# Token tiles of a layer norm and its projections: a second, column-wise copy of x in place of the transposes on TensorE

**Trace summary.** The page is one execution under the profiler, slowest core; times in us unless marked ns, Lnnn a source line. Parts: engine busy times, 40 slices in busy tenths (PEclk is TensorE's granted clock), DMA queues, the critical chain, the costliest instruction groups (busy, mean ns, idle before and its releaser), DMA issues. The chain is left out here.

```text
span 3474.8 us, 52328 instructions
## 1 busy us (share of the span) xinstructions
PE 3389.0 (98%) x19312; PEld 2384.8 (69%) x19312; DVE 2032.4 (58%) x3963; ACT 1373.2 (40%) x2618; POOL 1954.9 (56%) x611
## 2 busy tenths in 40 slices
PE   8999999699998999999999999999999999979999
PEld 6888888699998555555555555555555555538887
DVE  5444444322323887888787788778788877821111
ACT  2111111100000456666666666666666666650000
POOL 1212212111111489989898998989899998950000
PEclk9999999899998899999999999999999999989999
DMA  7454554444444202220220222022122202026555
GB/s 263 159 169 151 165 159 143 155 148 145 145 145 129 62 23 70 68 56 25 68 68 22 65 68 59 22 68 68 29 60 68 65 16 68 23 84 197 192 193 171
DMA packets 294579, 352.49 MB, mean 101 GB/s; under 512 B 52865, under 2 KB 206977, under 8 KB 294273
## 3 DMA queue, kind: packets, MB, share of 16 engines
q1 hardware_dynamic: 294400, 350.14, 33.1%
HBM read 202.22 MB, written 146.80 MB: 100 GB/s over the span
## 5 line engine op out<-in xcount | busy, mean ns | idle before, releaser
L887 POOL TENSOR_TENSOR p_probs<-p_probs 128x2048 f32<-128x2048 f32 (+3 forms) x474 | 1754.0, 3708 | 227.1 <-PE p_o L1012 174.5
L1069 DVE TENSOR_REDUCE p_mx<-p_sm 128x1 f32<-128x512 f32 (+3 forms) x2240 | 1365.1, 667 | 238.1 <-PE p_sm L971 211.2
L916 ACT ACTIVATE p_probs<-p_st 128x512 f32<-128x512 f32 (+1 forms) x2240 | 1168.4, 589 | 547.6 <-PE p_st L995 327.6
L971 PE MATMUL p_sm<-p_k_st,p_q_st 96*128 96x512 f32 x1536 | 619.8, 428 | 2.0 <-DVE p_mx L1069 1.1
L995 PE MATMUL p_st<-p_q_st,p_k_st 98*128 98x512 f32 x1536 | 587.1, 413 | 7.1 <-ACT p_probs L916 7.0
L1012 PE MATMUL p_o<-p_probs,p_v_st 128*32 128x512 f32 (+3 forms) x5120 | 547.8, 534 | 0.0
L971 PEld LDWEIGHTS p_sm<-p_k_st,p_q_st 96*128 96x128 f32 x1536 | 288.1, 191 | 241.2 <-DVE p_mx L1069 151.3
L995 PEld LDWEIGHTS p_st<-p_q_st,p_k_st 98*128 98x128 f32 x1536 | 287.2, 191 | 132.1 <-ACT p_probs L916 64.7
L222 POOL TENSOR_TENSOR p_rot<-p_by_cos,p_by_sin 128x1280 f32<-128x1280 f32 x32 | 94.7, 2960 | 467.7 <-DVE p_by_sin L374 467.7
L1012 PEld LDWEIGHTS p_o<-p_probs,p_v_st 128*32 128x32 f32 x5120 | 134.1, 109 | 265.6 <-issue 159.5
L94 PE MATMUL p_qkv<-p_w_hi,p_xt_hi 128*128 128x512 f32 x768 | 309.4, 403 | 4.8 <-DVE p_xt_lo L360 2.4
(11 more groups left out here) (94 smaller groups left out, 3751.1 us busy)
## 6 DMA issues: line engine op xcount, KB each, us to landing
p_q_st<-q_halves SPq DMA_DIRECT2D x192, 256.0 KB, 4.7
p_x<-in_L_attn_hidden_states SPq DMA_DIRECT2D x64, 512.0 KB, 4.2
xt_halves<-p_xt_hi SPq DMA_DIRECT2D x32, 512.0 KB, 5.1
xt_halves<-p_xt_lo SPq DMA_DIRECT2D x32, 512.0 KB, 5.7
q_halves<-p_f_hi SPq DMA_DIRECT2D x32, 512.0 KB, 3.3
q_halves<-p_f_lo SPq DMA_DIRECT2D x32, 512.0 KB, 4.1
p_xt_hi<-xt_halves SPq DMA_DIRECT2D x32, 512.0 KB, 3.8
p_xt_lo<-xt_halves SPq DMA_DIRECT2D x32, 512.0 KB, 4.6
```

Source lines behind the costliest of these rows:

```text
L887: pool.tensor_tensor(total, total, probs[:, place(g, t), :, q0:BANK], ALU.add).then_inc(add_ok, 1)
L916: act.activation(out, src, ACT.Exp, scale=SM_SCALE).then_inc(p_ok, 1)
L971: mm = pe.matmul(sm[:, at, :], queries(h0), k_st[u][0:MROW, x * BANK:(x + 1) * BANK], start=True, stop=True)
L1069: dve.tensor_reduce(out, src, AX.X, ALU.max).then_inc(piece_used, 1)
```

**Old kernel.**

| what | value |
|---|---|
| time, median of 3 | 3478.84 us |
| the profiled execution: its time, its span | 3476.6 us, 3474.8 us |
| TensorE busy over the span | 3389.0 us (98%) |
| 130 to 500 us: TensorE, VectorE, GpSimd busy | 370.00, 167.23, 74.39 us of 370.00 |
| granted clock there | 1.00 of full speed |
| transposes of x: count, mean | 256, 277 ns |
| idle time of TensorE before transposes of x | 9.0 us in all, behind VectorE's normalising |
| VectorE, normalising a tile (scalar operands), mean | 814 ns |
| VectorE, remainder of a tile (128x1024 less 128x1024), mean | 1225 ns |
| VectorE, remainder of one block of weights (128x1536), mean | 1755 ns |
| ScalarE, upper part of a tile, mean | 1026 ns |
| GpSimd, 128x1024 plus 128x1024, mean | 2425 ns |
| GpSimd, 1/sqrt of the variance of a tile, two steps, means | 221 and 567 ns |
| loads of a tile of x (512 KB), issue to landing, median | 4.2 us |
| small loads and stores (8 KB), issue to landing, median | 1.8 us |

**Task.**

```python
def _layernorm(x, axis=-1, eps=1e-05):
    m = jnp.mean(x, axis=axis, keepdims=True)
    v = jnp.var(x, axis=axis, keepdims=True)
    return (x - m) / jnp.sqrt(v + eps)
...
xn = _layernorm(x, axis=-1)            # x: 2 x 2048 tokens, 1024 features, float32
x = x + attention(xn, Wq, Wk, Wv, Wo) + ffn(xn, W_base, b_base, W_router, lora_A, lora_B)
# attention: q, k, v = xn @ Wq.T, xn @ Wk.T, xn @ Wv.T (32 query heads, 8 key/value heads of 32),
#            rotary on q and k, causal softmax, @ Wo.T
# ffn:       xn @ W_base.T + b_base, plus the two best of 8 low-rank adapters (rank 16) for each token
```

**Change tried.** The host adds an input `x_cols`, x with features on the partitions in blocks of 128 tokens. Statistics are still taken from x with tokens on the partitions. They are written to a row of DRAM and read back into all 128 partitions; GpSimd subtracts the means from the column-wise tile, VectorE multiplies by the reciprocal deviations, and the split works on this tile in SBUF. The transposes of x and their PSUM tile are gone. Loads and waits are reordered, at the start too. In the feed-forward stage the one semaphore for four constants becomes four.

```diff
-        tp = s.ps("tp", [P, KT * P])
+        xt = s.sb("xt", [P, 2, KT, P], F32)
+        stat = s.sb("stat", [P, 2, 2], F32)
+        stat_rows = s.sb("stat_rows", [P, 2, P, 2], F32)
...
+            def spread_stat(n, u):
+                wait_alone(sp, rstd_ok, n + 1, waited)
+                row = stat_s[bass.ds(n, 1), :]
+                sp.dma_start(row.rearrange("o (p s) -> (o p) s", s=2), stat[:, u, :]).then_inc(stat_out[u], 16)
+                if not before(n, 2):
+                    wait_alone(sp, xn_ok, n - 1, waited)
+                wait_alone(sp, stat_out[u], 8 * (n - u) + 16, waited)
+                sp.dma_start(stat_rows[:, u].rearrange("p t s -> p (t s)"),
+                             row.rearrange("o c -> (o c)").partition_broadcast(P)).then_inc(stat_in[u], 16)
...
+            load_x(0, 0)
+            load_weights(0)
+            load_xt(0, 0)
+            for k in range(1, 4):
+                load_weights(k)
+            spread_stat(0, 0)
+            load_x(1, 1)
+            load_xt(1, 1)
+            for k in range(4, STAGED):
+                load_weights(k)
+            load_x(2, 0)
+            spread_stat(1, 1)
+            for k in range(STAGED, KT):
+                load_weights(k)
...
+            def less_mean(n, u):
+                pool.wait_ge(xt_in[u], 8 * (n - u) + 16)
+                pool.wait_ge(stat_in[u], 8 * (n - u) + 16)
+                pool.tensor_tensor(xt[:, u], xt[:, u],
+                                   stat_rows[:, u, :, 0].unsqueeze(1).broadcast_to([P, KT, P]),
+                                   ALU.subtract).then_inc(xc_ok, 1)
...
             rstd_of(0, 0)
+            rstd_of(1, 1)
+            less_mean(0, 0)
...
-            def turn_x(n, u):
-                pe.wait_ge(xn_ok, n + 1)
...
-                for k in range(KT):
-                    mm = pe.transpose(tp[:, k * P:(k + 1) * P], x_t[:, u, k * P:(k + 1) * P], ident[:])
-                mm.then_inc(tp_ok, 1)
...
+            def by_rstd(n, u):
+                dve.wait_ge(xc_ok, n + 1)
+                dve.tensor_tensor(xt[:, u], xt[:, u],
+                                  stat_rows[:, u, :, 1].unsqueeze(1).broadcast_to([P, KT, P]),
+                                  ALU.mult).then_inc(xn_ok, 1)
...
-            normalise(0, 0)
+            stats(0, 0)
             lower_weights(0)
+            stats(1, 1)
+            lower_weights(1)
+            lower_weights(2)
+            by_rstd(0, 0)
+            lower_weights(3)
             x_lo(0, 0)
-            for k in range(1, KT):
+            for k in range(4, KT):
                 lower_weights(k)
...
             def tile(n, u):
...
+                if not known or n + 2 < TILES:
+                    stats(n + 2, u)
+                if not known or n + 1 < TILES:
+                    by_rstd(n + 1, 1 - u)
                 rotary(n, u, 0)
                 if not before(n, 1):
                     f_lo_sub(n - 1)
+                if not known or n + 1 < TILES:
+                    x_lo(n + 1, 1 - u)
                 rotary(n, u, 1)
...
                 rotary(n, u, 2)
...
@@ feed-forward stage, tensor engine
-            pe.wait_ge(consts_in, 64)
+            pe.wait_ge(ident_in, 16)
```

More of the change, by code:

```diff
@@ L96, in three_passes, with project_qkv @@
     return pe.matmul(out, sta_lo, mov_hi, start=False, stop=last)
-def project_qkv(nc, x, wqkv, wb, rope, ident_d, early, wb_in, q_s, k_s, v_s, xt_s):
+def project_qkv(nc, x, x_cols, wqkv, wb, rope, ident_d, early, wb_in, q_s, k_s, v_s, xt_s, stat_s):
     with ExitStack() as ctx:
@@ L109, in project_qkv @@
         bn = s.sb("bn", [P, 2, HID // BANK, 6], F32)
-        mean_var = s.sb("mean_var", [P, 2, 2], F32)
+        xt = s.sb("xt", [P, 2, KT, P], F32)
+        stat = s.sb("stat", [P, 2, 2], F32)
+        stat_rows = s.sb("stat_rows", [P, 2, P, 2], F32)
         var_eps = s.sb("var_eps", [P, 2], F32)
-        rstd = s.sb("rstd", [P, 2], F32)
         minus_half = s.sb("minus_half", [P, 1], F32)
@@ L136, in project_qkv @@
         rstd_ok = s.sem("rstd_ok")
+        xt_in = [s.sem("xt_in0"), s.sem("xt_in1")]
+        stat_out = [s.sem("stat_out0"), s.sem("stat_out1")]
+        stat_in = [s.sem("stat_in0"), s.sem("stat_in1")]
+        xc_ok = s.sem("xc_ok")
         xn_ok = s.sem("xn_ok")
-        tp_ok = s.sem("tp_ok")
         xh_ok = s.sem("xh_ok")
@@ L162, in _, with load_x, load_xt, load_weights @@
             sp.dma_start(ident[:], ident_d).then_inc(consts_in, 16)
-            def load(n, u):
+            def load_x(n, u):
                 if not before(n, 2):
-                    wait_alone(sp, tp_ok, n - 1, waited)
+                    wait_alone(sp, agg_ok, n - 1, waited)
                 sp.dma_start(x_t[:, u, :], x[bass.ds(n * P, P), :]).then_inc(x_in[u], 16)
-            load(0, 0)
-            for k in range(KT):
+            def load_xt(n, u):
+                if not before(n, 2):
+                    wait_alone(sp, xl_ok, n - 1, waited)
+                sp.dma_start(xt[:, u].rearrange("p k t -> p (k t)"), x_cols[bass.ds(n * P, P), :]
+                             ).then_inc(xt_in[u], 16)
+            def spread_stat(n, u):
+                wait_alone(sp, rstd_ok, n + 1, waited)
+                row = stat_s[bass.ds(n, 1), :]
+                sp.dma_start(row.rearrange("o (p s) -> (o p) s", s=2), stat[:, u, :]).then_inc(stat_out[u], 16)
+                if not before(n, 2):
+                    wait_alone(sp, xn_ok, n - 1, waited)
+                wait_alone(sp, stat_out[u], 8 * (n - u) + 16, waited)
+                sp.dma_start(stat_rows[:, u].rearrange("p t s -> p (t s)"),
+                             row.rearrange("o c -> (o c)").partition_broadcast(P)).then_inc(stat_in[u], 16)
+            def load_weights(k):
                 if k >= STAGED:
@@ L173, in _, with store_xt @@
                 sp.dma_start(w_nat[:, k % STAGED, :], wqkv[k * P:(k + 1) * P, :]).then_inc(w_in[k], 16)
-                if k == 2:
-                    load(1, 1)
-            sp.dma_start(rope_t[:], rope).then_inc(rope_in, 16)
-            sp.wait_ge(w_lo_ok, KT)
-            for k in range(KT):
-                sp.dma_start(early[:, k, :], wb[k * P:(k + 1) * P, :]).then_inc(wb_in[k], 16)
+            load_x(0, 0)
[12 more added lines that the diff above has]
+                load_weights(k)
+            sp.dma_start(rope_t[:], rope).then_inc(rope_in, 16)
+            def store_xt(n, u):
+                for half, t, ready in ((0, xt_hi, xh_ok), (1, xt_lo, xl_ok)):
+                    wait_alone(sp, ready, n + 1, waited)
+                    sp.dma_start(xt_s[half, bass.ds(n * P, P), :], t[:, u].rearrange("p k c -> p (k c)").bitcast(F32)
+                                 ).then_inc(xt_out[u], 16)
             def store(n, u):
                 toks = bass.ds(n * P, P)
[L183 to L186, removed]
                 wait_alone(sp, v_ok, n + 1, waited)
@@ L194, in store, with tile @@
                                  f[:, HID // P:FT, :].bitcast(F32)).then_inc(f_out, 16)
[L196 to L200, removed]
+            store_xt(0, 0)
+            def tile(n, u):
+                known = isinstance(n, int)
+                if not known or n + 3 < TILES:
+                    load_x(n + 3, 1 - u)
+                if not known or n + 2 < TILES:
+                    load_xt(n + 2, u)
+                    spread_stat(n + 2, u)
+                if known and n == 1:
+                    sp.wait_ge(w_lo_ok, KT)
+                    for k in range(KT):
+                        sp.dma_start(early[:, k, :], wb[k * P:(k + 1) * P, :]).then_inc(wb_in[k], 16)
+                if not before(n, 1):
+                    store(n - 1, 1 - u)
+                if not known or n + 1 < TILES:
+                    store_xt(n + 1, 1 - u)
+            by_pairs(sp, TILES - 2, tile)
+            tile(TILES - 2, 0)
+            tile(TILES - 1, 1)
+            store(TILES - 1, 1)
             sp.wait_ge(f_out, 64 * TILES)
@@ L213, in rstd_of @@
                 wait_alone(pool, agg_ok, n + 1, waited)
-                pool.tensor_scalar(var_eps[:, u:u + 1], mean_var[:, u, 1:2], EPS, None, ALU.add).then_inc(eps_ok, 1)
+                pool.tensor_scalar(var_eps[:, u:u + 1], stat[:, u, 1:2], EPS, None, ALU.add).then_inc(eps_ok, 1)
                 pool.wait_ge(eps_ok, n + 1)
-                pool.tensor_tensor(rstd[:, u:u + 1], var_eps[:, u:u + 1], minus_half[:], ALU.pow).then_inc(rstd_ok, 1)
+                pool.tensor_tensor(stat[:, u, 1:2], var_eps[:, u:u + 1], minus_half[:], ALU.pow).then_inc(rstd_ok, 1)
+            def less_mean(n, u):
[4 more added lines that the diff above has]
+                                   ALU.subtract).then_inc(xc_ok, 1)
             def rotate(n, u):
@@ L225, in _ @@
             rstd_of(0, 0)
+            rstd_of(1, 1)
+            less_mean(0, 0)
             def tile(n, u):
-                if not (isinstance(n, int) and n == TILES - 1):
-                    rstd_of(n + 1, 1 - u)
+                known = isinstance(n, int)
```

(64 more changed lines are left out.)

**Outcome.** Run time went down by 0.68%.

The changed kernel took 3451.93 us, the median of 4 runs (3451.5 to 3455.2), against 3477.8 us for the kernel before on the same chips (3476.25 to 3479.01, 4 runs). The ratio is 0.9932, with a 95% interval of 0.9919 to 0.9944: 25.9 us less. The profiled executions have spans of 3474.8 and 3450.0 us.

What follows compares the result with a forecast made beforehand. The prediction took TensorE, never idle from 130 to 500 us, to bound the projection stage. Its terms summed as 3478.8 - 25.5 + 12 - 8 = 3457 us, range 3449 to 3466, faster 0.92.

Steps and rivals of the forecast that it cites:

- Transposes of x: Projection stage: without eight transposes TensorE saves 0.85 us a tile, 25.5 us for 30 tiles.
- The new work of GpSimd and VectorE: Projection tiles: GpSimd about 2.4 us, VectorE 0.4 us more; remainder ready 12.5 us into 17.9 us, no TensorE wait.
- way to a slower kernel: Projection tiles: GpSimd and VectorE slow each other, 20.3 against 18.7 us a tile, about 3533 us; slower 0.03.
- The start: Before tile 1: first product at 24 to 29 us, 2 us come back, net loss of 12 us.
- The feed-forward stage: Its start: with identity and first tile alone, TensorE starts at about 635.5 us instead of 643.46, 8 us less.

**Why the prediction was right in its total and wrong in two of its terms.**

**Transposes of x.** Forecast: TensorE is never idle in the steady state, so 0.85 us a tile and 25.5 us in all leave the time. This is the main cause of the measured outcome. With eight transposes of a constant, which nothing reads, put back on TensorE in each tile of the changed kernel but the last, it took 3478.1 us instead of 3451.9: 26.2 us, as much as the whole gain of 25.9 us. In the trace a group of them delays TensorE by 0.88 us, 26.4 us for 30 tiles. TensorE had no gap in the 370 us from 130 to 500 us before, and has none after.

**The new work of GpSimd and VectorE.** Forecast: it is hidden, and the next tile is ready 12.5 us into a tile of 17.9 us. In the trace after, the remainder of the next tile is done about 12.4 us into a tile of 17.58 us, some 5 us before TensorE asks for it; TensorE doesn't wait in 130 to 500 us. GpSimd's subtraction takes 2.42 us, as the 2.43 us of its addition of the same size had said. The forecast's way to a slower kernel was that GpSimd and VectorE slow each other throughout, as where a 128x1024 subtraction of VectorE took 2.34 us beside GpSimd. It didn't come about: in the steady tile VectorE's multiplication took 1.23 us and its subtraction 1.22 us.

**The start, the step that failed.** Forecast: the first product at 24 to 29 us, 2 us of that given back before tile 1, and a net loss of 12 us. Measured: 37.3 us, 24.0 us later than before, of which 1.2 us came back, so tile 1 began 22.7 us later. The mechanism was the right one, its size was not. Three pieces had been left out or taken too small. GpSimd's two instructions on one element per partition for tile 1's statistics took 1.51 and 1.94 us instead of 0.22 and 0.57, since VectorE was just subtracting blocks of weights: 2.7 us. ScalarE had tile 0's upper part ahead of the fourth block of weights in its program, and VectorE that block ahead of tile 0's remainder, so the remainder waited 3.1 us after its operand was there (32.8 to 35.9 us). And tile 1's x, issued at 15.96 us behind the store's landing, was there at 22.8 us: 6.8 us instead of the median of 4.2 us of such loads before. With tile 0's subtraction moved ahead of tile 1's statistics on GpSimd, and tile 0's multiplication and split ahead of the fourth block of weights and of those statistics on VectorE, the first product came at 27.7 us. What is left of that against the 13.4 us before is in the main the trip through DRAM: the 1 KB store, issued at 8.1 us, landed at 15.5 us behind the blocks of weights, and the read back released GpSimd at 21.5 us, 13.5 us after VectorE began to normalise the same tile in the kernel before. How much of that is the trip itself and how much the loads around it, no run separates.

Nor does a first product 9.7 us sooner give back 9.7 us. With the engines' order changed so, the kernel took 3453.1 us, against 3451.9: SyncE still issued the last weights behind the second store and read back, and TensorE stood 5.3 us for them. With those loads moved ahead too, tile 1 began 5.0 us sooner than in the changed kernel, and the time was 3448.9 us, 3.0 less by the medians and 1.2 less against the kernel before that ran beside each. The next wait was for the rotary table, behind the same trip.

On GpSimd's long small instructions the Trainium skill bears, page SBUF — State Buffer, section SBUF: two separate sides: a VectorE instruction with two SBUF inputs and a GpSimd instruction that reads SBUF exclude each other for a whole instruction. The trace agrees: the 1.51 us end at 26.13 us, as the first of VectorE's two subtractions (24.34 us on, 1.69 us each on average) ends, and the 1.94 us end at 28.15 us, after the second.

On the store the Trainium skill bears, page DMA: Bandwidth & Descriptors, section Queues, rings and completion order: each DMA engine takes descriptors of a ring in order. The trace is in line with that: the 1 KB, issued behind both copies of x for tile 0 and four blocks of weights, took 7.4 us, against a median of 2.9 us over the stage.

**The feed-forward stage.** Forecast: TensorE waits for its own constant and the first tile alone, no longer for all four constants, 8 us less. Measured: 7.0 us by the first product in the two traces, and 7.6 us (interval 3 to 10) with this part alone in the kernel before. Right.

**Not in the forecast at all: the distance of matmuls.** The new tiles push the two split tiles of x to another place in SBUF, from 96 to 64 bytes past a multiple of 128, and the matmuls that load them as stationary operands follow each other at 228.9 instead of 233.3 ns: 72 matmuls x 31 tiles x 4.4 ns = 9.8 us. With 26.4 us of transposes this makes the 36.3 us that the steady state gained, to 0.1 us. Shifting those two tiles by 32 bytes alone, back to 96, made the changed kernel 8.8 us slower; shifting them by 32 bytes in the kernel before, to a multiple of 128, made it 11.7 us faster without any of the change.

**Nor was the clock.** The attention stage took 2.9 us less. Its code is untouched, but from before its first product TensorE is at half clock (1.2 GHz) for 30.7 us in the changed kernel and in the five variants of it that were run, and for 37.5 us in the kernel before, in its version shifted by 32 bytes and in its version with the new semaphores, whatever each took in all. The stage took 2010.0 to 2010.7 us in the first six and 2013.3 to 2014.2 us in the other three. TensorE had stood still for 12.4 to 12.9 us ahead of the stage in the six, and for 13.0 to 13.3 us in the three. That the two go together is all that the traces show; why one kernel has the long form and the other the short one stays open. So does the 1.4 us of the feed-forward stage.

So the sum was forecast as -25.5 + 12 - 8 = -21.5 us and is, by the two traces, -36.3 + 22.7 - 7.0 - 1.4 - 2.9, which makes -24.8 us before the terms are rounded. That the total lay in the range was luck: two misses of about 10 us, one in the start and one in the steady state, stood against each other. With 22.7 us for the start and the rest as forecast the sum would have been 3468 us, above the range's 3466.

**What to carry to other kernels.**

Where TensorE has no gap, price a removed instruction by the delay of the next one's start plus that one's longer first distance, not by its own duration (0.88 us here for a group that the profile shows as 1.04 us). When statistics or other small data take a detour through DRAM, walk through the first two tiles on every queue, including what stands behind the detour's waits: the steady state hid it, the start paid 22.7 us. And print the start addresses of the stationary operands before and after a change of tiles in SBUF: a shift of 32 bytes alone was worth 11.7 us here, more than the 7.6 us of the four semaphores, and such a shift can be mistaken for the effect of the change.

**What the runs showed of the hardware that was not expected.**

The start address of the stationary float32r operand sets the distance of 128x128x512 matmuls at full clock: 227.3 ns at a multiple of 128 bytes in the changed kernel, 227.6 to 228.5 ns in the kernel before (226.7 ns in the output stage), 228.9 ns at 64 past one, 233.3 ns at 96 past one. The moving operand stayed where it was. Other remainders weren't tried with 512 columns.

GpSimd instructions on one element per partition took 1.51 and 1.94 us beside VectorE subtractions with two SBUF inputs, against 0.22 and 0.57 us alone. The two runs with another order at the start show the same 1.51 and 1.94 us.
